# Sharing four shift matrices between two engines, and a fp32 eviction moved from VectorE to ScalarE

## The chip, the cores and the metric

The kernel runs on one core of a Trainium2 chip, which has five instruction streams that run at the same time and meet through semaphores: TensorE (PE) for matrix products, VectorE (DVE), ScalarE (ACT) and GpSimd (POOL) for elementwise work, SyncE (SP) for most of the transfers. The metric is the device time of one execution in microseconds. Before the change it is 2712.24 us, the median of three runs (2711.05 to 2712.44).

## What is computed

A token tower of four layers over 32 sequences of 128 tokens, width 256, 16 heads of 16, then one attention layer with rotary embedding, then eight experts with gathered tokens:

```python
for l in range(L):                                   # L = 4
    h = _layernorm(x, ln1_w[l], ln1_b[l])
    q, k, v = h @ wq[l], h @ wk[l], h @ wv[l]        # by heads
    attn = softmax(where(causal, q @ k.T * scale, -inf))
    x = x + (attn @ v) @ w_proj[l] + b_proj[l]
    h2 = _layernorm(x, ln2_w[l], ln2_b[l])
    x = x + relu(h2 @ w1[l] + b1[l]) @ w2[l] + b2[l]
h = x + rotary_attention(_layernorm(x))
out = h + experts(_layernorm(h))                     # gather, gelu, scatter-add
```

All products are made from values split into a high and a low 16-bit half, since the result must have fp32's accuracy.

## The kernel before, in words

**Steps and slots.** Groups of four sequences go through a pipeline. Step n works on three groups at once: A is the projections q, k, v of instance n, B the attention of instance n-1, C the output projection and the feed-forward part of instance n-2. There are 40 instances (8 groups by 4 layers, then 8 groups of the rotary layer), so the steps run from n = 0 to n = 41; n = 2 to 31 have all three parts of the tower's form, n = 32 and 33 have rotary projections (A) beside the tower's feed-forward part (C), and n = 34 to 40 belong to the rotary layer (n = 38 and 39 also gather the experts' weights, n = 40 the experts' first tokens, each by one indirect DMA a slot from GpSimd's queue). The function `walk` calls each engine's `step` in this order. A step has 16 slots, one attention unit of four heads each. Tables (A_TOWER, C_TOWER and so on) say in which slot which product of A and C is made; each engine goes through the slots in order, and its instructions run in the order in which they are written.

**One attention unit u, made over several slots.** TensorE makes the scores into ps_s (slot u-2, lines 742 and 745). VectorE takes the negated row maxima into negm (slot u-2, line 1082). The second product makes the transposed scores, from which the maximum must be taken per column: so ScalarE makes four shift matrices in the function `shifts` (slot u-1, line 627), each the mask plus one head's negm as a bias, and TensorE adds them by multiplying them with the identity (slot u, line 756) ahead of the product of keys and queries (line 757) into ps_st. ScalarE takes the exponential of ps_st into pr (slot u, line 656). GpSimd makes pr_lo, what the high half of pr leaves (line 531). TensorE multiplies both with the values in slot u+2 (lines 771 and 772), VectorE divides by the sums (o_hl, line 1090), GpSimd adds the two halves into cx (line 512).

**Other work in the same slots.** GpSimd computes the inverse deviations a_rs and c_rs of the layer norms (line 506) and adds the bias rows (line 516). VectorE normalises with them: a_x in slot 1, c_x in slot 6 (line 1004). A: evictions of q and k by ScalarE (line 646) and of their low halves by VectorE (line 1116; rotary: lines 1124, 1130 and 1097). C: transposes of cx (slots 2 and 3, line 815), output projection (slots 4 and 5, line 826), transposes of c_x (slot 7, line 831), the first feed-forward product in eight pieces, two a slot, in slots 8 to 11 (line 879), the second in slots 12 to 15 (line 888). Two PSUM banks ps_c take turns in C; a bank is given back by c_free.

**The first feed-forward product before the change.** For each piece j ScalarE evicts the bank by Relu straight into the high half hid (line 676), VectorE evicts the same bank by another instruction into act32 in fp32 (line 1172) and then takes the low half as act32 minus the high half (line 1176). The bank is free when VectorE's eviction is done. The experts are made in another way already: ScalarE makes act32 (line 707), then copies it to the high half (line 710).

## Time and profile before

| | before |
|---|---|
| median of the runs | 2712.24 us |
| profiled execution | 2708.1 us |
| its span, first to last instruction | 2706.3 us |
| PE busy | 84% |
| DVE busy | 71% |
| ACT busy | 62% |
| POOL busy | 47% |
| shift matrices on ACT, 2560 | 812.2 us |
| fp32 evictions on DVE (line 1172), 256 | 188.1 us |

The busy time of an engine is the time in which it had an instruction at work. It doesn't say what bounds the kernel: for that one needs the chain of waits and, stretch by stretch, what ended each engine's idle time. In the timeline each line gives the start in us from the span's start, how long the instruction or the run of equal instructions took, engine, line of the kernel, what it writes and reads, its shape, how many, and in brackets how long the engine stood idle before it and which instruction ended that.

### The profile page before, as it was taken

What the parts mean: (1) busy time and instruction counts of PE and PEld (TensorE: products, weight loads), DVE (VectorE), ACT (ScalarE), POOL (GpSimd) and SP (SyncE); (2) the same over time, 40 slices, a digit from 0 to 9 for tenths busy, and PEclk for the clock granted to TensorE, in tenths of its full rate; (3) what the DMA queues carried; (4) which work ended last, traced back from release to release, by engine and by line L of the source; (5) the groups of instructions that cost most, each with busy time, mean ns of one, the idle gap of its engine ahead of it and who ended that gap; (6) DMA issues with size and microseconds to landing.
All of it is one profiled execution on the core that took longest, in us unless ns stands there. A gap on an engine that the chain in (4) does not pass through costs nothing.

```text
span 2706.3 us, 66440 instructions
## 1 busy us (share of the span) xinstructions
PE 2269.2 (84%) x22224; PEld 1666.2 (62%) x22224; DVE 1918.8 (71%) x3691; ACT 1677.0 (62%) x4110; POOL 1278.1 (47%) x1533
## 2 busy tenths in 40 slices
PE   3788989988888999888899989888888666667996
PEld 1566667766666666666666666666655444455764
DVE  3777777777777777777777777677777666565653
ACT  0666766656666766666666656666655556567652
POOL 4454445444454444444554444445444334574443
PEclk8899999999999999999999999999999888789998
DMA  6322322223222323422222343222222234333441
GB/s 152 91 56 57 72 58 54 48 64 84 49 48 57 71 55 57 100 49 49 49 48 56 71 72 64 49 49 48 48 48 48 63 72 100 64 92 127 137 135 42
DMA packets 174596, 186.30 MB, mean 69 GB/s; under 512 B 38161, under 2 KB 146577, under 8 KB 174225
## 3 DMA queue, kind: packets, MB, share of 16 engines
q1 hardware_dynamic: 167056, 164.77, 28.1%
q0 software_dynamic: 7168, 16.92, 2.1%
q8 instruction: 192, 3.15, 0.5%
q14 instruction: 180, 1.47, 0.2%
HBM read 129.20 MB, written 52.43 MB: 67 GB/s over the span
## 4 chain that ended last, share of the span: by engine, by line
PE 51%; DVE 19%; issue 14%; DMA 6%; ACT 4%; POOL 4%; DVEq 1%; SPq 1%; ACTq 0%; POOLq 0%
PE ps_c L879 13%; PE ps_c L888 12%; PE ps_a L804 4%; DVE negm L1082 3%; PE ps_a L785 3%; DVE a_x L1004 3%; DMA out_dram<-ks,e_idx 3%; PE ps_s L742 3%; PE ps_s L745 3%; PE ps_st L757 3%; PE ps_st L756 3%; PE ps_c L826 2%; DVE x L1204 2%; DVE c_x L1004 1%; ACT shift L627 1%
## 5 line engine op out<-in xcount | busy, mean ns | idle before, releaser
L531 POOL TENSOR_TENSOR pr_lo<-pr 128x512 f16<-128x512 f32 x640 | 693.5, 1084 | 1104.2 <-ACT pr L656 1088.7
L627 ACT ACTIVATE shift<-mask_ts,negm 128x128 bf16<-128x128 bf16 x2560 | 812.2, 390 | 243.0 <-DVE negm L1082 242.2
L1082 DVE TENSOR_REDUCE negm<-ps_s 128x4 f32<-128x512 f32 x640 | 437.3, 684 | 266.2 <-PE ps_s L745 265.7
L656 ACT ACTIVATE pr<-ps_st 128x512 f32<-128x512 f32 x640 | 371.7, 581 | 106.1 <-PE ps_st L757 106.0
L756 PE MATMUL ps_st<-ident,shift 128*128 128x128 bf16 x2560 | 372.7, 226 | 75.5 <-ACT shift L627 75.5
L879 PE MATMUL ps_c<-c_xt,w1s 128*128 128x512 f16 x1728 | 402.3, 383 | 7.9 <-DVE act L1172 4.8
L757 PE MATMUL ps_st<-qs,ks 128*128 128x128 f16 x2560 | 372.7, 225 | 3.8 <-issue 3.6
L888 PE MATMUL ps_c<-w2s,hid 128*128 128x256 f16 x3072 | 356.2, 272 | 0.7 <-issue 0.3
L756 PEld LDWEIGHTS ps_st<-ident,shift 128*128 128x128 bf16 x2560 | 257.4, 101 | 124.1 <-ACT shift L627 88.4
L742 PE MATMUL ps_s<-mask_ts,ident 128*128 128x512 bf16 x640 | 255.6, 399 | 67.6 <-DMA ks<-stack_d 53.4
L888 PEld LDWEIGHTS ps_c<-w2s,hid 128*128 128x128 f16 x3072 | 290.6, 98 | 34.7 <-DVE hid L1176 0.5
L757 PEld LDWEIGHTS ps_st<-qs,ks 128*128 128x128 f16 x2560 | 259.3, 101 | 42.1 <-issue 6.2
L879 PEld LDWEIGHTS ps_c<-c_xt,w1s 128*128 128x128 f16 x1728 | 159.8, 98 | 184.3 <-issue 7.3
L745 PE MATMUL ps_s<-ks,qs 128*128 128x256 f16 x1280 | 255.9, 283 | 0.0
L1172 DVE TENSOR_SCALAR act<-ps_c,b1c 128x512 f32<-128x512 f32 x256 | 188.1, 747 | 87.3 <-ACT hid L676 87.3
L676 ACT ACTIVATE hid<-ps_c,b1c 128x512 f16<-128x512 f32 x256 | 175.7, 687 | 94.7 <-PE ps_c L879 88.3
L771 PE MATMUL ps_o<-vs,pr 128*128 128x33 f16 x2560 | 214.6, 179 | 23.1 <-DVE o_hl L1090 20.5
L804 PE MATMUL ps_a<-a_xt,wa 128*128 128x512 f16 x768 | 191.1, 386 | 43.3 <-DVE qk_hl L1116 38.5
L771 PEld LDWEIGHTS ps_o<-vs,pr 128*128 128x128 bf16 x2560 | 189.9, 98 | 40.1 <-issue 15.9
L772 PE MATMUL ps_o<-vs,pr_lo 128*128 128x33 f16 x2560 | 211.5, 178 | 0.0
L516 POOL TENSOR_TENSOR x<-x,row 128x256 f32 (+1 forms) x256 | 191.5, 748 | 0.0
L1204 DVE SCALAR_TENSOR_TENSOR x<-ps_c,x 128x512 f32 (+1 forms) x144 | 99.2, 689 | 121.9 <-PE ps_c L888 94.7
(133 smaller groups left out, 3733.3 us busy)
## 6 DMA issues: line engine op xcount, KB each, us to landing
stack_d<-qk_hl SPq DMA_DIRECT2D x80, 512.0 KB, 2.8
qs<-stack_d SPq DMA_DIRECT2D x160, 256.0 KB, 5.0
ks<-stack_d SPq DMA_DIRECT2D x320, 128.0 KB, 4.8
raw_f<-in_L_tok_w_dram SPq DMA_DIRECT2D x8, 1024.0 KB, 5.8
raw_f<-in_L_ffn_W_dram SPq DMA_DIRECT2D x8, 1024.0 KB, 5.4
pr<-in_L_ffn_W_dram SPq DMA_DIRECT2D x7, 1024.0 KB, 6.4
out_dram<-x SPq DMA_DIRECT2D x8, 512.0 KB, 6.9
tokens_d<-c_x SPq DMA_DIRECT2D x4, 512.0 KB, 6.2
```

The costliest lines, as they stand in the source:

```text
L531: nc.gpsimd.tensor_tensor(pr_lo[:, s % 4].rearrange("p h t -> p (h t)"), flat, hi_view(flat), ALU.subtract).then_inc(p_lo, 1)
L627: last = nc.scalar.activation(shift[:, u % 2, h, :], mask_ts[:, :], ACT.Identity, bias=negm[:, u % 4, h:h + 1])
L656: nc.scalar.activation(pr[:, s % 4], ps_st[s % 2][:], ACT.Exp, scale=SCORE).then_inc(p_exp, 1)
L742: mm(dst[:], ident16[:], mask_ts[:, :].unsqueeze(1).broadcast_to([P, 4, T]), start=True, stop=False)
L745: last = mm(dst[:, 2 * z:2 * z + 2, :], qs[:, pi, p, tok(bb)], ks[:, pi, p, :, tok(bb)], start=False, stop=z == 1)
L756: mm(dst[:, h, :], shift[:, u % 2, h, :], ident16[:], start=True, stop=False)
L757: last = mm(dst[:, h, :], ks[:, pb, p, h % 2, tok(bb)], qs[:, pb, p, tok(bb)], start=False, stop=True)
L771: mm(dst, hi_view(pr[:, u % 4, h, :]), v, start=True, stop=False)
L804: last = mm(ps_a[:, :], w, a_xt[:, kt, hx, :], start=z == 0, stop=z == len(terms) - 1)
L879: last = mm(bank[:, :], w[:, hw, kt, P * j:P * j + P], c_xt[:, kt, hx, :], start=z == 0, stop=z == len(terms) - 1)
L888: last = mm(bank[:, D * i:D * i + D], hid[:, hx, kt, T * bb:T * bb + T], w[:, hw, kt, :], start=z == 0, stop=z == len(terms) - 1)
L1082: V.tensor_reduce(negm[:, u % 4, :], ps_s[u % 2][:], AX_X, ALU.max, negate=True).then_inc(mx, 1)
```

## The change

Two edits. The third and fourth of a unit's shift matrices are no longer made by two ScalarE instructions but by one addition on GpSimd with a semaphore of its own, placed at the head of each slot, so ahead of that slot's pr_lo; TensorE waits for it between the second and the third head. And the first feed-forward product is evicted once, by ScalarE in fp32, and its high half is a second ScalarE instruction that reads this fp32 copy; VectorE only takes the low half.

```diff
--- before.py
+++ after.py
@@ -63,6 +63,7 @@
 NCH = E * CAP // P
 HOT = 256
 EPS = 1e-5
+HA = 2
 WS = 16.0
 LOADS_A, LOADS_C = 7 * 16, 5 * 16
 STACK_Q, STACK_K = 4 * 16, 8 * 16
@@ -227,7 +228,7 @@
     r_sum, r_hi, r_lo = sem("r_sum"), sem("r_hi"), sem("r_lo")
     st_out = sem("st_out")
     st_q, st_k = sem("st_q"), sem("st_k")
-    shifted = sem("shifted")
+    shifted, shifted_p = sem("shifted"), sem("shifted_p")
     s_ready, mx, st_ready, p_exp, p_lo, pv = sem("s_ready"), sem("mx"), sem("st_ready"), sem("p_exp"), sem("p_lo"), sem("pv")
     o_rec, o_free, o_ctx = sem("o_rec"), sem("o_free"), sem("o_ctx")
     c_stat, c_mvs, c_ves, c_rstd, c_xn = sem("c_stat"), sem("c_mvs"), sem("c_ves"), sem("c_rstd"), sem("c_xn")
@@ -520,9 +521,20 @@
                                     bass.IndirectOffsetOnAxis(ap=e_idx[:, e, ch:ch + 1].bitcast(U32), axis=0)
                                     ).then_inc(m_x[e % 2], 16)
 
+        def shifts(i, u):
+
+            pool.wait_ge(mx, i * UNITS + u + 1)
+            wait(pool, st_ready, i * UNITS + u - 1)
+            nc.gpsimd.tensor_tensor(shift[:, u % 2, HA:4, :], mask_ts[:, :].unsqueeze(1).broadcast_to([P, 4 - HA, T]),
+                                    negm[:, u % 4, HA:4].unsqueeze(2).broadcast_to([P, 4 - HA, T]), ALU.add).then_inc(shifted_p, 1)
+
         def step(n, par, ga, gc, la, lc, A, B, C, prep):
             b, c = n - 1, n - 2
             for s in range(SLOTS):
+                if B and s < SLOTS - 1:
+                    shifts(b, s + 1)
+                elif A and s == SLOTS - 1:
+                    shifts(n, 0)
                 if B:
 
                     pool.wait_ge(p_exp, b * UNITS + s + 1)
@@ -571,6 +583,7 @@
                         pool.wait_ge(a_ready, ua(INST - 1, True) + 2)
                     expert_rows(s // (CAP // P), s % (CAP // P))
 
+        pool.wait_ge(s_init, 2)
         walk(pool, step)
 
         rows = out[0:MB].rearrange("b t d -> (b t) d")
@@ -623,7 +636,7 @@
 
                 act.wait_ge(mx, i * UNITS + u + 1)
                 wait(act, st_ready, i * UNITS + u - 1)
-                for h in range(4):
+                for h in range(HA):
                     last = nc.scalar.activation(shift[:, u % 2, h, :], mask_ts[:, :], ACT.Identity, bias=negm[:, u % 4, h:h + 1])
                 last.then_inc(shifted, 1)
 
@@ -673,7 +686,10 @@
                     else:
                         if j == 0:
                             act.wait_ge(s_bias_c, lc * 3 + 3)
-                        nc.scalar.activation(hid[:, 0, j, :], bank[:, :], ACT.Relu, bias=b1c[:, j:j + 1]).then_inc(c_hi, 1)
+                        wait(act, c_lo, c * KF + max(j - 1, 0))
+                        nc.scalar.activation(act32[:, j % 2, :], bank[:, :], ACT.Relu, bias=b1c[:, j:j + 1]).then_inc(c_free, 1)
+                        act.wait_ge(c_free, uc(c, False) + k + 1)
+                        nc.scalar.activation(hid[:, 0, j, :], act32[:, j % 2, :], ACT.Copy).then_inc(c_hi, 1)
 
                 if prep == "x" and s == X_SLOT:
                     split_hi(0, 0, e_raw2_0)
@@ -753,6 +769,8 @@
                 wait(pe, p_exp, b * UNITS + u - 1)
                 for h in range(4):
                     p = 2 * quad + h // 2
+                    if h == HA:
+                        pe.wait_ge(shifted_p, b * UNITS + u + 1)
                     mm(dst[:, h, :], shift[:, u % 2, h, :], ident16[:], start=True, stop=False)
                     last = mm(dst[:, h, :], ks[:, pb, p, h % 2, tok(bb)], qs[:, pb, p, tok(bb)], start=False, stop=True)
                 last.then_inc(st_ready, 1)
@@ -1161,18 +1179,17 @@
                             dve.wait_ge(s_row1, c * GB + 2 * j + 2)
                         residual(bank, gc, j, WS * WS if C == "t" else WS)
                         continue
+                    if kind == "f1":
+                        continue
                     order = k + 1 if k < 2 else k - 1
                     dve.wait_ge(c_hi, hc(c, C != "t") + order)
                     if kind == "ct":
                         V.tensor_tensor(cxt[:, j, 1, :], bank[:, :], cxt[:, j, 0, :], ALU.subtract).then_inc(c_free, 1)
                     elif kind == "t":
                         V.tensor_tensor(c_xt[:, j, 1, :], bank[:, :], c_xt[:, j, 0, :], ALU.subtract).then_inc(c_free, 1)
-                    else:
-                        wait(dve, c_lo, c * KF + max(j - 1, 0))
-                        V.tensor_scalar(act32[:, j % 2, :], bank[:, :], b1c[:, j:j + 1], 0.0, ALU.add, ALU.max).then_inc(c_free, 1)
                 for k, kind, j in c_uses(C, s):
                     if kind == "f1":
-                        dve.wait_ge(c_free, UC + k + 1)
+                        dve.wait_ge(c_hi, hc(c, False) + k - 1)
                         V.tensor_tensor(hid[:, 1, j, :], act32[:, j % 2, :], hid[:, 0, j, :], ALU.subtract).then_inc(c_lo, 1)
                 if C in ("t", "e") and s in (LN_C_SLOT - 1, LN_C_SLOT):
                     j = s - (LN_C_SLOT - 1)
```

## Rows read from the trace of the kernel before

**Rows 1.** The page, part 4: the chain that ended last, share by engine

```profile
PE 51%; DVE 19%; issue 14%; DMA 6%; ACT 4%; POOL 4%; DVEq 1%; SPq 1%; ACTq 0%; POOLq 0%
```

**Rows 2.** The waits: who waited for whom, us, times, longest us

```profile
PE ps_st L756 <- ACT shift L627: 75.5, 87, 4.0
...
PE ps_c L815 <- POOL cx L512: 25.9, 29, 1.4
```

**Rows 3.** Timeline of PE in an ordinary step, slots 2 to 7

```profile
914.85 0.23 PE L756 MATMUL ps_st<-ident,shift 128*128 128x128 bf16 x1 [0.79 <-ACT shift L627]
...
917.08 0.63 PE L815 MATMUL ps_c<-cst,cx 128*128 128x128 f32 x4 [0.98 <-POOL cx L512]
...
920.83 0.23 PE L756 MATMUL ps_st<-ident,shift 128*128 128x128 bf16 x1 [1.13 <-ACT shift L627]
...
922.57 1.47 PE L826 MATMUL ps_c<-wp,cxt 128*128 128x256 f16 x12 [0.49 <-DVE cxt L1167]
...
933.31 1.09 PE L831 MATMUL ps_c<-cst,c_x 128*128 128x128 f32 x8 [0.35 <-DVE c_x L1004]
```

**Rows 4.** Timeline of POOL in the same step, slots 0 to 6

```profile
914.07 1.02 POOL L506 TENSOR_TENSOR a_rs<-a_ve,half 128x4 f32<-128x4 f32 x1
915.43 1.04 POOL L531 TENSOR_TENSOR pr_lo<-pr 128x512 f16<-128x512 f32 x1 [0.34 <-ACT pr L656]
916.43 0.50 POOL L512 TENSOR_TENSOR cx<-o_hl 128x128 f32<-128x128 f32 x1
916.90 0.77 POOL L516 TENSOR_TENSOR x<-x,row 128x256 f32 x1
917.63 1.08 POOL L531 TENSOR_TENSOR pr_lo<-pr 128x512 f16<-128x512 f32 x1
...
930.11 1.02 POOL L506 TENSOR_TENSOR c_rs<-c_ve,half 128x4 f32<-128x4 f32 x1
931.10 1.04 POOL L531 TENSOR_TENSOR pr_lo<-pr 128x512 f16<-128x512 f32 x1
```

**Rows 5.** The page, part 5 (mean ns of one after the comma), and ACT in slot 3

```profile
L627 ACT ACTIVATE shift<-mask_ts,negm 128x128 bf16<-128x128 bf16 x2560 | 812.2, 390 | 243.0 <-DVE negm L1082 242.2
...
919.50 1.28 ACT L627 ACTIVATE shift<-mask_ts,negm 128x128 bf16<-128x128 bf16 x4 [1.16 <-DVE negm L1082]
```

**Rows 6.** Timeline of DVE: slots 1 and 6 of the same step, slot 1 of step 36

```profile
915.46 3.41 DVE L1004 TENSOR_SCALAR a_x<-x,a_mv,a_rs 128x256 f32 x4
...
931.16 2.09 DVE L1004 TENSOR_SCALAR c_x<-x,c_mv,c_rs 128x256 f32 x4 [0.21 <-POOL c_rs L506]
...
2203.26 1.80 DVE L1004 TENSOR_SCALAR a_x<-x,a_mv,a_rs 128x256 f32 x4
```

**Rows 7.** Timeline of ACT in an expert, one piece and the next

```profile
2519.84 0.69 ACT L707 ACTIVATE act<-ps_c,e_b1c 128x512 f32<-128x512 f32 x1
...
2521.10 0.67 ACT L707 ACTIVATE act<-ps_c,e_b1c 128x512 f32<-128x512 f32 x1
```

**Rows 8.** Timeline of ACT in the ordinary step, exponentials of slots 10 and 11

```profile
946.13 0.58 ACT L656 ACTIVATE pr<-ps_st 128x512 f32<-128x512 f32 x1
...
949.81 0.57 ACT L656 ACTIVATE pr<-ps_st 128x512 f32<-128x512 f32 x1
```

**Rows 9.** Timelines of PE and DVE in step 17, slots 10 to 12

```profile
1067.13 2.76 PE L879 MATMUL ps_c<-c_xt,w1s 128*128 128x512 f16 x12 [0.22 <-DVE act L1172]
...
1082.84 2.07 DVE L1036 TENSOR_SCALAR w1s<-raw_f,lnw 128x1024 f16<-128x1024 f32 x2
```

**Rows 10.** Timelines of PE and DVE in step 32, slots 9 to 11

```profile
1988.52 2.76 PE L879 MATMUL ps_c<-c_xt,w1s 128*128 128x512 f16 x12 [2.10 <-DVE act L1172]
...
1990.24 1.53 DVE L1097 TENSOR_TENSOR qk_hl<-raw_f,qk_hl 128x512 f16<-128x512 f32 x1
```

**Rows 11.** Timeline of POOL in step 40, its first pr_lo and its end

```profile
2421.20 1.04 POOL L531 TENSOR_TENSOR pr_lo<-pr 128x512 f16<-128x512 f32 x1 [6.17 <-ACT pr L656]
...
2456.29 0.46 POOL L512 TENSOR_TENSOR cx<-o_hl 128x128 f32<-128x128 f32 x1
```

## The prediction

> **What bounds the kernel now.** I read first the chain that ended last: over the whole span half of it is TensorE, a fifth VectorE, and ScalarE and GpSimd hold 4% each [rows 1]. So neither engine that the change loads or relieves is the bound on average, and the question is in which slots of a step they end a wait. The list of waits names two that touch this change: TensorE for ScalarE's shift matrices, 75.5 us in 87 waits, and for GpSimd's sum of contexts, 25.9 us in 29 [rows 2]. Then I read one ordinary tower step (910 to 968 us) engine by engine. In its slots 8 to 15 TensorE never stops: there the feed-forward products alone fill it. Its idle time is in slots 1 to 7; five rows show what ended most of it [rows 3]: 0.79 us for the shift matrices (slot 2), 0.98 for GpSimd's sum (slot 2), 1.13 for the shift matrices (slot 4), 0.49 and 0.35 for VectorE. GpSimd has no gap at all between 915.43 and 918.68 us [rows 4]. So the stretch in which ScalarE is late is also the stretch in which GpSimd has a queue, and that decides this change.
>
> **The change, part by part.**
> *ScalarE loses two of four shifts a unit.* Four take 1.28 us where one takes 0.39, so they start (1.28 - 0.39) / 3 = 0.30 apart [rows 5], and two take 0.69: 0.59 less. Hidden where TensorE is full, it can be worth something in slots 2 and 4 only, if the other two matrices come no later.
>
> *GpSimd gains one 128x256 addition a unit, ahead of the unit's low half (pr_lo).* No row shows this instruction. Bounds: its pr_lo of 512 elements takes 1.04 us and cannot be beaten by more than half (0.52); that same 1.04 is the upper end [rows 4]. The fp32 additions of 128 and 256 elements take 0.50 and 0.77 [rows 4], so about 0.23 us plus 2.1 ns an element; pr_lo, which like the new addition mixes one fp32 operand with 16-bit ones, gives (1.04 - 0.23) / 512 = 1.6 ns an element beyond the same 0.23, so 0.63 for 256. I take s = 0.65, near to that and below the 0.77 of the fp32 row.
> By the Trainium skill (GPSIMD Engine Reference, Elementwise — side-by-side cycle accounting), two inputs cost about 2.6 cycles an element at 1.2 GHz, an estimate of 0.55 us for 256 elements; with the fixed 0.23 from the rows it would be 0.78, and the sum below 16 us more.
>
> Worked through the ordinary step (GpSimd's queue in program order; it is free at 915.09, after the inverse deviation a_rs [rows 4]): shift of unit 2 until 915.74, pr_lo 916.75, cx 917.22, row sum 917.95, shift of unit 3 until 918.60, pr_lo 919.65, row sum 920.38, shift of unit 4 until 921.03. TensorE's product of unit 4, now at 920.83 [rows 3], gets its first two heads earlier and its last two at 921.08; one pair of products and one pair of weights of 0.11 us a head later it goes on at 921.30, then 0.65 for the scores and 0.2 for the values: 922.15. The projection behind it, which started at 922.57 because it waited for ScalarE and VectorE [rows 3], can start there: their part is ready at about 921.7, since ScalarE's shift now ends 0.59 us earlier. Gain 0.42 us; it falls by 3 x (s - 0.65), because three shifts lie on that queue. In slot 7 a part is given back. VectorE's four c_x normalisations start when c_rs is there; today one pr_lo holds the first, the other three follow, 2.09 us [rows 6]. Now the shift comes between: the first waits for the shift, the second for pr_lo, and the end is s - 0.33 = 0.32 later counted from c_rs. TensorE waits for that end (the 0.35 us of slot 7 [rows 3]). Net for an ordinary step: -0.42 + 0.32 = **-0.10 us**, plus 4 x (s - 0.65). Tower steps of this form: 27 (n = 2 to 31 without the three that prepare the projection's weights), -2.7 us.
>
> On the shared access: today each of four a_x normalisations, 3.41 us together [rows 6], ends about 0.15 us after one of the four GpSimd instructions from 915.43 on [rows 4], while in step 36 the same four take 1.80 us [rows 6]. The two engines take turns by whole instructions. By the Trainium skill (SBUF — State Buffer, Who interferes with whom) it is an exclusive lock held for a whole instruction; the trace agrees. For a_x this is harmless: a short shift takes the place of a second pr_lo among the four, and a_x ends near 918.1, before 918.87.
>
> *ScalarE's second pass over the first feed-forward product.* Each of 256 products has now a Relu into fp32 and a copy. The experts do just this: from one activation to the next 1.26 us [rows 7]. A slot with two products then holds 2 x 1.26, two shifts (0.59) and the exponential (0.58 [rows 8], of which the next instruction overlaps 0.1): 3.59 us. A slot lasts 3.68 [rows 8]. So it fits, by 0.09 us, and is taken at nothing. If it didn't fit, it would be ScalarE's excess in 2 slots of each of 32 steps.
>
> *VectorE loses 256 evictions (line 1172: 188.1 us busy in all by the profile's table, 0.73 each).* In the ordinary step these lie beside a full TensorE: nothing. In the three steps that prepare the feed-forward weights behind them (n = 9, 17 and 25), VectorE is late: TensorE waits 0.22 us for the eviction, and the scaling of w1 starts only at 1082.84 behind it [rows 9]; 1 us each, -3. In the two steps that carry rotary projections and feed-forward at once (n = 32 and 33), TensorE waits 2.10 us for an eviction, and the last low half of K, with which the way over DRAM begins, is written at 1990.24 behind three pairs of them [rows 10]. Counting VectorE's queue without them, but with the wait for ScalarE's copy, I get 2.8 us earlier for each: -5.5.
>
> *The steps behind the tower.* In n = 34 to 37, -1 in all (ScalarE's 0.59 in slots 2 to 4 against more turns at the shared access, 0.3 a step). In n = 38 to 40 GpSimd also issues indirect DMAs, one a slot, and has a queue: between 2421.20 and 2456.29 it stands still for hardly 0.9 us [rows 11]. There 15 additions of 0.67 less 0.9 of gap lie on the path: +9.1. In 38 and 39 the transfer of K hides most; 2.8 for both. Tail +11.9. The first attention step: -0.5.
>
> **Sum.** -2.7 - 3 - 5.5 - 1 - 0.5 + 11.9 = -0.8 us. The profiled execution took 2708.1 (span 2706.3 and 1.8 around it), 4.1 below the median of the runs; I add the difference to the median, 2712.2 - 0.8 = 2711.4, say 2711. In terms of s, 0.65 being taken: 0.07 us more on the addition is 27 x 0.28 + 15 x 0.07 = 8.6 us. At 0.52 the kernel comes to 2695, at 1.04 to 2759.
>
> **The rivals.**
> *The addition is slow and GpSimd's queue paces slots 2 to 5 (slower).* It decides from s = 0.70 on, where the sum passes +5.4. For it: the repeated operands (one matrix over two heads, one number over 128 columns) have no like on GpSimd here, and nothing says that 16-bit operands help when they are repeated. Against: pr_lo reads a strided 16-bit view without harm. At 0.77, as the fp32 row sum: +0.38 x 27 - 10 + 13.7 = +14, 2726; at 1.04 2759.
> *GpSimd keeps up (faster).* If the addition is under 0.6, or the wait for it is covered by the two heads that come first, most of ScalarE's 0.59 passes: at 0.55, 27 x -0.5 - 10 + 10.3 = -13, 2699. For it: the 0.79 and 1.13 us of the ordinary step, 31 times, are 60 of the 75.5 us that TensorE waits for shifts [rows 2, 3]. Against: the full queue of [rows 4].
> *ScalarE becomes the bound of the feed-forward slots.* If its copy cost 0.1 us more there than in the experts, both products of slots 10 and 11 slip by 0.1 each, less the 0.09 of room: 0.2 us a step, +7 us, 2718. It also would be seen as TensorE waiting for c_free.
> *The change does nothing that can be seen*: that is the forecast itself, as a balance of terms of 10 us on either side, not as an absence of effects.
>
> **How the numbers follow.** Forecast, gains and costs balance: 0.36, own range 2702 to 2720. GpSimd keeps up: 0.28. Slow addition: 0.31. ScalarE the bound: 0.05. The range goes from s = 0.52 (2695) to about s = 0.87 (2739), which leaves out half of the slow case above 0.8 and little below. A measurement of this kernel can tell about 0.2%, 5.4 us, from no change. Of the forecast 0.28 lies within it and the rest is split; with the rivals that makes faster 0.33, same 0.29, slower 0.38.
>
> **What would show it.** The addition's own mean (0.65) decides most: look at it first. In an ordinary step: TensorE's 0.79 us in front of the slot 2 product grows (to about 1.7, now for GpSimd), the 0.98 for cx shrinks, the 1.13 becomes less, the 0.49 goes; slots 8 to 15 stay without a gap and 3.68 us each. The four c_x take some 2.5 us. Steps 32 and 33 lose the 2.10 us wait. From 2420 us on, GpSimd is the chain and the stretch to the last pr_lo is 9 us longer. I am wrong if the addition is not between 0.6 and 0.7, if a feed-forward slot lasts longer than 3.7 us, or if the tail grows by less than 5.

## The result, and the profile after

| | before | after |
|---|---|---|
| median of the runs | 2711.8 us (4 runs) | 2732.7 us (2727.7 to 2735.3, 4 runs) |
| ratio to before | | 1.0078, 95% interval 1.0062 to 1.0094 |
| profiled execution, its span | 2708.1, 2706.3 us | 2727.7, 2725.8 us |
| PE, DVE, ACT, POOL busy | 84, 71, 62, 47% | 84, 66, 54, 61% |

Forecast was 2711 and "no change"; the kernel became 20.9 us slower, inside the range of 2695 to 2739. On a second chip it was 2733.0 against 2708.2 (below). The profiled execution is the fastest of the four, 5 us under their median. The page after, from its parts 1, 4 and 5:

```profile
PE 2289.2 (84%) x22224; PEld 1680.7 (62%) x22224; DVE 1807.3 (66%) x3435; ACT 1477.8 (54%) x3086; POOL 1669.5 (61%) x2173
...
PE 56%; DVE 14%; issue 12%; POOL 7%; DMA 5%; ACT 3%; DVEq 1%; SPq 1%; POOLq 0%; ACTq 0%
...
L774 PE MATMUL ps_st<-ident,shift 128*128 128x128 bf16 x2560 | 390.8, 228 | 97.0 <-POOL shift L528 84.5
L528 POOL TENSOR_TENSOR shift<-mask_ts,negm 128x256 bf16<-128x256 bf16 x640 | 422.9, 661 | 71.7 <-DVE negm L1100 63.8
```

Two things are to be seen. The new addition takes 0.66 us on average, and TensorE stands still for 97.0 us in front of the shift matrices' products, 84.5 us of it for GpSimd, where it waited 75.5 us for ScalarE [rows 2]; GpSimd's part of the chain has gone from 4 to 7% [rows 1]. No single line there says where 20 us went. For that one goes step by step. Below, step n runs from ScalarE's first eviction of V in step n to that in step n + 1; all numbers are of profiled executions:

| stretch | before | after | again, other chip | change (the two) | forecast |
|---|---|---|---|---|---|
| up to step 1 | 68.1 | 63.9 | 68.6 | -4.2, +0.5 | 0 |
| step 1 | 54.8 | 57.7 | 60.5 | +2.9, +5.7 | -0.5 |
| 24 ordinary tower steps | 1420.6 | 1423.5 | 1422.0 | +2.9, +1.4 | -2.4 |
| 6 steps with weights (n = 8, 9, 16, 17, 24, 25) | 395.8 | 400.0 | 398.0 | +4.2, +2.2 | -3.3 |
| n = 32, 33 | 139.2 | 138.0 | 137.8 | -1.2, -1.4 | -5.5 |
| n = 34 to 37 | 234.3 | 240.3 | 239.8 | +6.0, +5.5 | -1.0 |
| n = 38, 39 | 108.2 | 109.8 | 112.3 | +1.6, +4.1 | +2.8 |
| from there to the end | 285.3 | 292.7 | 292.5 | +7.4, +7.2 | +9.1 |

(The first stretch varied from 63.9 to 70.3 us between all kernels of this study, and for the changed kernel between 63.9 and 68.6, so nothing is read from it.) Each stretch from step 1 to n = 37 came out above the forecast.

The timelines of PE, POOL and DVE in the same ordinary step as [rows 3, 4, 6] (it starts 0.32 us later in this execution), slots 2 to 7:

```profile
914.58 0.23 PE L774 MATMUL ps_st<-ident,shift 128*128 128x128 bf16 x1 [0.20 <-ACT shift L640]
...
916.40 0.23 PE L774 MATMUL ps_st<-ident,shift 128*128 128x128 bf16 x1 [1.42 <-POOL shift L528]
...
917.99 0.63 PE L833 MATMUL ps_c<-cst,cx 128*128 128x128 f32 x4 [0.57 <-POOL cx L513]
...
919.26 0.23 PE L774 MATMUL ps_st<-ident,shift 128*128 128x128 bf16 x1 [0.42 <-POOL shift L528]
...
921.04 0.22 PE L774 MATMUL ps_st<-ident,shift 128*128 128x128 bf16 x1
...
922.39 1.47 PE L844 MATMUL ps_c<-wp,cxt 128*128 128x256 f16 x12
...
933.73 1.09 PE L849 MATMUL ps_c<-cst,c_x 128*128 128x128 f32 x8 [0.95 <-DVE c_x L1022]
...
929.93 1.02 POOL L507 TENSOR_TENSOR c_rs<-c_ve,half 128x4 f32<-128x4 f32 x1
930.92 0.61 POOL L528 TENSOR_TENSOR shift<-mask_ts,negm 128x256 bf16<-128x256 bf16 x1
931.49 1.09 POOL L543 TENSOR_TENSOR pr_lo<-pr 128x512 f16<-128x512 f32 x1
932.54 0.66 POOL L528 TENSOR_TENSOR shift<-mask_ts,negm 128x256 bf16<-128x256 bf16 x1
...
930.98 2.69 DVE L1022 TENSOR_SCALAR c_x<-x,c_mv,c_rs 128x256 f32 x4 [0.21 <-POOL c_rs L507]
```

The early slots went nearly as foreseen: in slot 2 0.79 grew to 0.20 + 1.42 and 0.98 shrank to 0.57; in slot 4 the 1.13 in front of unit 4 (921.04) and the 0.49 in front of the projection (922.39) are gone. The 0.42 at 919.26 belongs to slot 3: it is a new wait for GpSimd, between the second and the third head of unit 3, that the forecast didn't have. The projection starts 0.50 us earlier than before, counted from the start of the step; 0.42 was forecast. The c_x slot did not go as foreseen. The four normalisations take 2.69 us and TensorE waits 0.95 for them instead of 0.35. Three GpSimd instructions come in a row here, not two: the shifts of units 7 and 8 with a pr_lo between them. Taken one by one, the four normalisations last 0.70, 1.12, 0.70 and 0.40 us, and each of the first three ends about 0.15 us after one of these GpSimd instructions; before the change they lasted 1.12, 0.40, 0.40 and 0.40. One tile's view of c_x shows the same for all steps (min/median/max ns, then who waited: us, times):

```profile
L1022 DVE TENSOR_SCALAR c_x<-x,c_mv,c_rs x144: 399/698/1262, 144.4 to 2293.9; 128x256 f32 x112, 128x256 f32<-128x256 f32 x32
...
  PE ps_c L849: 32.1, 32
```

and before the change:

```profile
L1004 DVE TENSOR_SCALAR c_x<-x,c_mv,c_rs x144: 398/403/1132, 146.9 to 2283.7; 128x256 f32 x112, 128x256 f32<-128x256 f32 x32
...
  PE ps_c L831: 11.8, 30
```

The median normalisation went from 0.40 to 0.70 us, and TensorE's wait behind them from 11.8 to 32.1 us. In the rotary steps it is worse. The same tile in the stretch from 2080 to 2320 us with step 36's own row of the timeline, before, and then the tile after:

```profile
L1004 DVE TENSOR_SCALAR c_x<-x,c_mv,c_rs x16: 400/402/691, 2106.2 to 2283.7; 128x256 f32 x16
...
2225.57 1.66 DVE L1004 TENSOR_SCALAR c_x<-x,c_mv,c_rs 128x256 f32 x4
```

```profile
L1022 DVE TENSOR_SCALAR c_x<-x,c_mv,c_rs x16: 399/899/1262, 2110.4 to 2293.9; 128x256 f32 x16
```

The timelines of DVE and POOL in step 36 show four GpSimd instructions back to back. The first ends just before the normalisations begin, the other three lie under them; together the normalisations take 3.11 us where they took 1.66:

```profile
2231.71 3.11 DVE L1022 TENSOR_SCALAR c_x<-x,c_mv,c_rs 128x256 f32 x4
...
2231.08 0.61 POOL L528 TENSOR_TENSOR shift<-mask_ts,negm 128x256 bf16<-128x256 bf16 x1
2231.65 1.04 POOL L543 TENSOR_TENSOR pr_lo<-pr 128x512 f16<-128x512 f32 x1
2232.65 0.66 POOL L528 TENSOR_TENSOR shift<-mask_ts,negm 128x256 bf16<-128x256 bf16 x1
2233.27 1.08 POOL L543 TENSOR_TENSOR pr_lo<-pr 128x512 f16<-128x512 f32 x1
```

TensorE's next product of A, which waits for the work that VectorE has queued behind c_x, in step 36 before and after (timelines of PE):

```profile
2228.48 1.37 PE L804 MATMUL ps_a<-a_xt,raw_a 128*128 128x512 f16 x4 [1.99 <-DVE raw_f L1124]
```

```profile
2236.08 1.04 PE L822 MATMUL ps_a<-a_xt,raw_a 128*128 128x512 f16 x4 [3.31 <-DVE raw_f L1142]
```

In steps 34, 35 and 37 this wait has the same two lengths to 0.01 us. In the kernel with units 7 and 8 on ScalarE (below) it is 1.83 to 1.99.

**The granted clock.** Of the 24 ordinary steps, 4 ran before the change with a mean granted clock under 0.98; after it 13, and 12 on the other chip. Three stretches of 2 us in the early slots of step 14 (length, busy us of PE, PEld, DVE, ACT, POOL, then the granted clock), after:

```profile
856.80:858.80 2.00, 1.02 (x15) 0.78 (x15) 1.88 (x5) 1.26 (x3) 2.00 (x4) 0.98 0.00 0
858.80:860.80 2.00, 1.67 (x12) 1.53 (x13) 1.76 (x3) 0.52 (x2) 2.00 (x4) 0.50 0.00 0
860.80:862.80 2.00, 2.00 (x21) 1.60 (x20) 1.50 (x3) 1.21 (x5) 2.00 (x4) 0.67 0.00 0
```

In the first stretch TensorE was busy for 1.02 of 2 us. In the second its clock was at the lower of its two levels, 1.2 GHz, throughout (0.50), and in the third for about two thirds of the time (0.67). Before the change the mean of this step is 1.00. Taking only the steps that had a full clock before: the 10 that lost it are 0.72 us longer than before on average, and the 10 that kept it 0.19 us shorter (other chip: 8 steps +0.65, 12 steps -0.11). So where the clock held, an ordinary step came out near the forecast (-0.10), though by other terms than those forecast (below).

### The profile page after: what moved, and what is told of

Same layout as the page of the kernel before. It is cut to its first block, busy times and chain, and to the rows that moved or that the text cites. A ratio compares the mean times of both kernels' runs of the same rounds, so it can differ in the third digit from the quotient of the medians.

```text
span 2725.8 us, 66319 instructions
## 1 busy us (share of the span) xinstructions
PE 2289.2 (84%) x22224; PEld 1680.7 (62%) x22224; DVE 1807.3 (66%) x3435; ACT 1477.8 (54%) x3086; POOL 1669.5 (61%) x2173
## 4 chain that ended last, share of the span: by engine, by line
PE 56%; DVE 14%; issue 12%; POOL 7%; DMA 5%; ACT 3%; DVEq 1%; SPq 1%; POOLq 0%; ACTq 0%
PE ps_c L897 13%; PE ps_c L906 12%; PE ps_a L822 4%; PE ps_a L803 4%; PE ps_st L774 3%; PE ps_st L775 3%; PE ps_s L758 3%; PE ps_s L761 3%; DMA out_dram<-ks,e_idx 2%; DVE c_x L1022 2%; DVE negm L1100 2%; POOL shift L528 2%; PE ps_c L844 2%; DVE x L1221 2%; PE ps_st L906 1%
## 5 line engine op out<-in xcount | busy, mean ns | idle before, releaser
L543 POOL TENSOR_TENSOR pr_lo<-pr 128x512 f16<-128x512 f32 x640 | 680.4, 1063 | 604.1 <-ACT pr L669 603.5
L640 ACT ACTIVATE shift<-mask_ts,negm 128x128 bf16<-128x128 bf16 x1280 | 438.6, 391 | 249.1 <-DVE negm L1100 247.6
L774 PE MATMUL ps_st<-ident,shift 128*128 128x128 bf16 x2560 | 390.8, 228 | 97.0 <-POOL shift L528 84.5
L528 POOL TENSOR_TENSOR shift<-mask_ts,negm 128x256 bf16<-128x256 bf16 x640 | 422.9, 661 | 71.7 <-DVE negm L1100 63.8
L775 PE MATMUL ps_st<-qs,ks 128*128 128x128 f16 x2560 | 391.6, 228 | 7.0 <-issue 7.0
L1193 DVE TENSOR_TENSOR hid<-act,hid 128x512 f16<-128x512 f32 x256 | 203.9, 796 | 208.6 <-ACT hid L692 208.6
L513 POOL TENSOR_TENSOR cx<-o_hl 128x128 f32<-128x128 f32 x320 | 154.1, 482 | 106.6 <-DVE o_hl L1108 102.5
L690 ACT ACTIVATE act<-ps_c,b1c 128x512 f32<-128x512 f32 x256 | 175.5, 686 | 51.9 <-PE ps_c L897 51.9
```

The lines of the kernel that those rows point to most:

```text
L528: nc.gpsimd.tensor_tensor(shift[:, u % 2, HA:4, :], mask_ts[:, :].unsqueeze(1).broadcast_to([P, 4 - HA, T]), negm[:, u % 4, HA:4].unsqueez ...
L543: nc.gpsimd.tensor_tensor(pr_lo[:, s % 4].rearrange("p h t -> p (h t)"), flat, hi_view(flat), ALU.subtract).then_inc(p_lo, 1)
L640: last = nc.scalar.activation(shift[:, u % 2, h, :], mask_ts[:, :], ACT.Identity, bias=negm[:, u % 4, h:h + 1])
L774: mm(dst[:, h, :], shift[:, u % 2, h, :], ident16[:], start=True, stop=False)
L775: last = mm(dst[:, h, :], ks[:, pb, p, h % 2, tok(bb)], qs[:, pb, p, tok(bb)], start=False, stop=True)
```

## The experiments

Twelve runs were made, of eleven kernels: one is the change again, and one was measured twice. Each was timed in five rounds beside the kernel before on the same chip, which took 2705.2 to 2709.8 us there; the changes below are the difference of the medians, and the interval is that of the ratio. Theory A is mainly that the loss comes from VectorE and GpSimd taking turns at c_x, plus the additions that lie on the path in the last steps. The rivals are named where they stand.

| kernel | median us | to before, us | ratio, 95% interval |
|---|---|---|---|
| first edit alone | 2787.4 | +80.1 | 1.0281 to 1.0308 |
| second edit alone | 2694.8 | -12.4 | 0.9939 to 0.9967 |
| both, units 7 and 8 on ScalarE | 2702.1 | -5.1 | 0.9964 to 0.9986 |
| both, units 2 to 4 on ScalarE | 2739.0 | +31.8 | 1.0107 to 1.0136 |
| the change again | 2733.0 | +24.8 | 1.0078 to 1.0104 |
| both, GpSimd in the tower only | 2709.6 | +1.4 | 0.9998 to 1.0017 |
| both, GpSimd at units 2 to 4 of the tower only | 2685.2, again 2681.6 | -22.9, -28.2 | 0.9888 to 0.9928, 0.9883 to 0.9913 |
| second edit and two idle additions a step | 2729.5 | +21.4 | 1.0059 to 1.0092 |
| first edit alone, not at units 9 to 12 | 2754.3 | +44.5 | 1.0154 to 1.0182 |
| both, GpSimd at unit 4 of the tower only | 2680.5 | -29.4 | 0.9880 to 0.9910 |
| first edit alone, not at units 9 to 13 | 2728.4 | +23.1 | 1.0078 to 1.0112 |

### Each edit alone

The first edit alone is the changed kernel with the old eviction. This is ScalarE's part; VectorE's fp32 eviction and the wait of its low half are put back too:

```diff
-                        wait(act, c_lo, c * KF + max(j - 1, 0))
-                        nc.scalar.activation(act32[:, j % 2, :], bank[:, :], ACT.Relu, bias=b1c[:, j:j + 1]).then_inc(c_free, 1)
-                        act.wait_ge(c_free, uc(c, False) + k + 1)
-                        nc.scalar.activation(hid[:, 0, j, :], act32[:, j % 2, :], ACT.Copy).then_inc(c_hi, 1)
+                        nc.scalar.activation(hid[:, 0, j, :], bank[:, :], ACT.Relu, bias=b1c[:, j:j + 1]).then_inc(c_hi, 1)
```

> Only the first edit: GpSimd makes two of a unit's four shift matrices, the first feed-forward product is evicted as before (ScalarE into 16 bits, VectorE into fp32). Theory A (GpSimd's new instruction is the whole loss, and the other edit gives a few us back): slower than the changed kernel or as slow, ratio to before 1.008 to 1.012, 2734 to 2744 us. Rival B (ScalarE, 3.6 of 3.68 us full in slots 8 to 11, is the loss): close to before, 2708 to 2716 us.

The second edit alone has ScalarE make all four matrices. From here on the kernels differ in the units whose third and fourth matrix GpSimd makes, one list for the tower and one for the rotary layer; this is how (the semaphore's counts follow from the lists):

```diff
+POOL_T, POOL_R = (), ()
...
+    def on_pool(kind, u):
+        return u in (POOL_R if kind == "r" else POOL_T)
...
-                for h in range(HA):
+                for h in range(HA if on_pool(kind, u) else 4):
```

> Only the second edit: ScalarE evicts the first feed-forward product in fp32 and copies its high half; all four shift matrices stay on ScalarE, whose slots with two products now hold 4 shifts, 4.2 us of work in 3.68 us. Theory A: the wait of 2.10 us in steps 32 and 33 goes, but ScalarE is too full in slots 10 and 11 (0.5 us over in each, 30 steps, part of it absorbed in slot 12): 2710 to 2735 us, so this edit needs the first one. If ScalarE's excess is absorbed wholly: 2703 to 2709 us. Rival B, in which this edit alone makes the loss: 2740 us or more.

Both sets of expectations missed. The first edit alone costs 80 us, where 2734 to 2744 or 2708 to 2716 us was expected; the second gives 12 us, more than any theory had. Both together give +24.8, where the sum of the two would be +67.7. The second edit alone could have lost in slots 10 and 11, where ScalarE has more work than fits. These slots do last 4.12 us there (ScalarE's exponentials of step 15 start at 944.54, 948.66 and 952.78) instead of 3.68, but TensorE has no gap in them, so the excess is absorbed. What the first edit meets without the second is in the timelines of DVE and POOL in the feed-forward slots of its step 15:

```profile
970.05 2.13 DVE L1191 TENSOR_TENSOR hid<-act,hid 128x512 f16<-128x512 f32 x2
972.10 0.68 DVE L1097 TENSOR_REDUCE negm<-ps_s 128x4 f32<-128x512 f32 x1
972.70 1.39 DVE L1187 TENSOR_SCALAR act<-ps_c,b1c 128x512 f32<-128x512 f32 x2
974.01 2.12 DVE L1191 TENSOR_TENSOR hid<-act,hid 128x512 f16<-128x512 f32 x2
...
972.85 0.61 POOL L528 TENSOR_TENSOR shift<-mask_ts,negm 128x256 bf16<-128x256 bf16 x1 [1.23 <-DVE negm L1097]
974.16 1.43 POOL L543 TENSOR_TENSOR pr_lo<-pr 128x512 f16<-128x512 f32 x1 [0.70 <-ACT pr L669]
```

Two low halves, which VectorE reads from and writes to SBUF, take 2.1 us; in the kernel before they take 1.28 in the same slots. The mean over all low halves is 1.04 us where it was 0.69. The eviction from PSUM is as long as before (0.74 us each by this page, 0.75 before), and the maximum too. So a slot's work on VectorE grows past a slot's length: from one maximum to the next it is 3.96 us (972.10 to 976.06), where a slot lasted 3.68. VectorE becomes a bound of the feed-forward slots, and TensorE, which had no gap there, now waits for it, longest in this step for a low half (timeline of PE):

```profile
981.15 0.50 PE L903 MATMUL ps_c<-w2s,hid 128*128 128x256 f16 x3 [0.63 <-DVE hid L1191]
```

With the second edit two evictions a slot are gone from VectorE, and TensorE has no gap in these slots of step 15. The low half is longer there too (0.80 us mean after), but most of that is not the additions' doing: with the second edit alone it is 0.77. By the Trainium skill (SBUF — State Buffer, Who interferes with whom) an operation of VectorE with two inputs in SBUF contends with a GpSimd operation that reads SBUF, and the later one waits for the whole of the other. The trace agrees: the low half, with two inputs in SBUF, went from 0.69 to 1.04 us, and the eviction, whose data is in PSUM, stayed at 0.74.

### Which units: the c_x slots or the early slots

> The changed kernel, but units 7 and 8 have all four shift matrices made by ScalarE: the two GpSimd additions that lie between c_rs and the end of the four c_x normalisations are gone. If the turns that VectorE takes with GpSimd there are the main loss (c_x took 2.69 us for 2.09 before in an ordinary step, 3.11 for 1.66 in step 36): c_x back at 2.1 and 1.7 us, 0.5 us less a tower step and over 1 us a rotary step, 2711 to 2718 us. If the queue in slots 2 to 4 is the main loss: 2726 to 2731 us.

> The changed kernel, but units 2, 3 and 4 have all four shift matrices made by ScalarE, so GpSimd's queue behind a_rs is as before and TensorE's waits in slots 2 to 4 too. If the turns at c_x are the main loss, this loses the 0.5 us that slot 4 gained and keeps c_x late: 2728 to 2738 us. If the longer wait of TensorE in slot 2 is the main loss (in the profile the granted clock falls to 0.5 for some 3 us behind it in more steps than before): 2716 to 2724 us.

Taking GpSimd off units 7 and 8 (its additions in slots 6 and 7) brings the kernel from 25 us above the kernel before to 5 us below; 2711 to 2718 was theory A's figure and 2702.1 is better still. The tile's view of c_x in that kernel:

```profile
L1031 DVE TENSOR_SCALAR c_x<-x,c_mv,c_rs x144: 399/403/1177, 148.8 to 2267.5; 128x256 f32 x112, 128x256 f32<-128x256 f32 x32
...
  PE ps_c L858: 11.6, 29
```

Both numbers are those of the kernel before. Taking it off units 2 to 4 instead gives 2739.0, 7 us more than the change itself, so the early slots carry a gain, not the loss. Theory A had 2728 to 2738 there and missed by 1 us; the rival, that the longer wait in slot 2 is the loss, had 2716 to 2724 and falls.

### The turns by themselves, and the steps behind the tower

The change once more, as the anchor of this batch:

> The changed kernel once more, on the chip of this batch, as the anchor for the others: both theories expect 0.6 to 1.0% above the kernel before, some 2724 to 2734 us where the one before takes 2707.

It came as expected (2733.0). Then GpSimd in the tower only:

```diff
+POOL_T, POOL_R = (0, 1, 2, 3, 4, 5, 6, 7, 8, 9, 10, 11, 12, 13, 14, 15), ()
```

> The changed kernel, but GpSimd makes the two matrices only in the tower's 32 steps; in the eight steps behind them ScalarE makes all four. Theory A (places: each addition costs what it meets in its own slot): the stretch from the last step's projection of V on was 7.4 us longer after the change, and steps 34 to 39 were 7.6 longer, so 10 to 15 us below the changed kernel, 2713 to 2720. Rival C (the granted clock: the tower's steps lose because it falls more often, and the rest is small): within 4 us of the changed kernel.

It is 23 us below the anchor where 10 to 15 was expected, so rival C falls (the clock still fell in 13 ordinary steps of this kernel). In profiled executions against the anchor: n = 34 to 37 take 232.1 instead of 239.8 us, n = 38 and 39 109.2 instead of 112.3, the tail 283.0 instead of 292.5. What is left is a tower in which the gains (second edit, unit 4) and the losses (c_x, step 1, the clock) cancel.

Then the second edit with two additions a step whose result nobody reads (and one more before the first step):

```diff
+    nobody = sb("nobody", [P, 2, T], BF16)
...
+            if u in (7, 8):
+                pool.wait_ge(mx, i * UNITS + u + 1)
+                pool.wait_ge(shifted_p, i * 2 + u - 6)
+                nc.gpsimd.tensor_tensor(nobody[:, :, :], mask_ts[:, :].unsqueeze(1).broadcast_to([P, 2, T]),
+                                        half[:, 0:2].unsqueeze(2).broadcast_to([P, 2, T]), ALU.add).then_inc(shifted_p, 1)
```

> The second edit alone, all matrices on ScalarE, plus one GpSimd addition of the same shape ahead of each of units 7 and 8, in every step, into a buffer that nobody reads. Theory A (turns: an addition between VectorE's c_x normalisations costs by itself, whoever uses its result): 0.6 us in 31 tower steps and 1 to 1.5 in the steps behind, 2716 to 2726, against 2694.8 without. Rival D (units 7 and 8 lost because their own matrices came late): nobody waits for these, so 2693 to 2700.

2729.5 us. Each against the kernel before on its chip, this is 34 above the second edit alone (+21.4 and -12.4): more than theory A's 2716 to 2726, and far from rival D's 2693 to 2700. The tile's view of c_x, and the timelines of POOL and DVE in step 28:

```profile
L1039 DVE TENSOR_SCALAR c_x<-x,c_mv,c_rs x144: 400/698/1262, 147.3 to 2304.6; 128x256 f32 x112, 128x256 f32<-128x256 f32 x32
...
  PE ps_c L866: 33.1, 32
...
1739.69 0.61 POOL L537 TENSOR_TENSOR nobody<-mask_ts,half 128x256 bf16<-128x256 bf16 x1
1740.27 1.09 POOL L558 TENSOR_TENSOR pr_lo<-pr 128x512 f16<-128x512 f32 x1
1741.32 0.65 POOL L537 TENSOR_TENSOR nobody<-mask_ts,half 128x256 bf16<-128x256 bf16 x1
...
1739.76 2.69 DVE L1039 TENSOR_SCALAR c_x<-x,c_mv,c_rs 128x256 f32 x4 [0.21 <-POOL c_rs L516]
```

Two additions that no one waits for bring back the 2.69 us and the 0.698 us median to the digit. So the loss at units 7 and 8 is the turns, and not that the units' own matrices come late. The 24 ordinary steps take 1434.7 us against 1420.1, which is 0.61 each; the six steps with weights take 8.0 more (397.9 against 389.9), n = 32 and 33 4.5 (139.3 against 134.8), n = 34 to 39 5.8.

### A version that keeps the gain

> Both edits, but GpSimd makes the two matrices only for units 2, 3 and 4 of the tower's steps. Theory A: only there does TensorE wait for ScalarE's matrices. Steps at full clock with those units on GpSimd and units 7 and 8 on ScalarE were 0.84 us below the kernel before, and putting units 2 to 4 back cost 0.54: 27 x 0.5 to 0.84 below the second edit alone (2694.8), so 2672 to 2682. Rival C (three additions on a full queue lengthen the wait in slot 2, the clock falls, and the gain is gone): 2690 to 2700.

> Both edits, GpSimd makes the two matrices of unit 4 alone, in tower steps. The prediction put the whole gain of the early slots at unit 4 (TensorE waited there 1.13 us for ScalarE's matrices and 0.49 for VectorE behind it) and none at unit 2. Theory A: so it stays: as good as units 2 to 4 or a little better, since the queue ahead of it is shorter by two additions, 2678 to 2687. Rival F (slot 2 carries half of the gain: before the product of unit 2 and the contexts behind it TensorE waited 0.78 + 0.98 us, and with units 2 to 4 on GpSimd 0.20 + 1.07 + 0.61): 2688 to 2694.

> Both edits, GpSimd for units 2 to 4 in the tower, once more beside the one with unit 4 alone: its first measurement spread from 2673 to 2692. Both theories expect 0.8 to 1.1% below the kernel before, some 2678 to 2688.

Units 2 to 4 gave 2685.2 and then 2681.6 us, unit 4 alone 2680.5: the same within the runs. The first value is just above theory A's 2672 to 2682 and below rival C's range; with unit 4 alone rival F falls. PE in the ordinary step 15 of the kernel with unit 4 alone:

```profile
906.58 0.23 PE L783 MATMUL ps_st<-ident,shift 128*128 128x128 bf16 x1 [0.79 <-ACT shift L649]
...
908.81 0.83 PE L842 MATMUL ps_c<-cst,cx 128*128 128x128 f32 x4 [0.81 <-POOL cx L521]
...
924.72 1.09 PE L858 MATMUL ps_c<-cst,c_x 128*128 128x128 f32 x8 [0.36 <-DVE c_x L1031]
```

The waits of 1.13 and 0.49 us [rows 3] are gone, as in the changed kernel, and the one behind c_x is back at 0.36. Its 24 ordinary steps take 1408.0 us, 0.50 each less than with the second edit alone. With the one with units 2 to 4 this is the fastest kernel of the study, 1.05% below the kernel before, with 32 of the 640 additions.

### Why the first edit alone costs 80 us

The first edit alone, with units 9 to 12 and then 9 to 13 on ScalarE (lists without them):

> The first edit alone (VectorE evicts as before), but in the slots with first feed-forward products, units 9 to 12, ScalarE makes all four matrices. Theory A: the first edit alone took 80 us more than the kernel before because VectorE's low half of the product takes turns with two GpSimd instructions instead of one (1.04 us mean against 0.69), and VectorE is full in those slots; without them what is left is the changed kernel's cost of 33 to 38 us over the second edit alone, on top of 2707: 2738 to 2746. Rival E (the loss of the first edit alone lies where VectorE's queue is late for other reasons, in slots 2 to 7): 2765 to 2788.

> As the run before with the first edit alone off units 9 to 12 (2754 us, 1.68% above the kernel before), but unit 13 is on ScalarE too. In that run one pair of VectorE's low halves in a step was still long: 2.56 us against 1.28, beside GpSimd's addition for unit 13; the three pairs before it were back at 1.28. Theory A: that pair is what kept it above the 33 to 38 us that the first edit costs on top of the second one: 2740 to 2748 now (1.1 to 1.4% above the kernel before). Rival E (the rest lies elsewhere): 2751 to 2757.

The first gave +44.5 us, 8 above theory A's range and 11 under rival E's. In its step 15 three of four pairs of low halves are back at 1.28 us, and one is not, beside the addition for unit 13 (timelines of DVE and POOL):

```profile
959.39 1.28 DVE L1200 TENSOR_TENSOR hid<-act,hid 128x512 f16<-128x512 f32 x2
...
963.08 2.56 DVE L1200 TENSOR_TENSOR hid<-act,hid 128x512 f16<-128x512 f32 x2
...
963.04 0.62 POOL L537 TENSOR_TENSOR shift<-mask_ts,negm 128x256 bf16<-128x256 bf16 x1
963.61 1.49 POOL L552 TENSOR_TENSOR pr_lo<-pr 128x512 f16<-128x512 f32 x1
```

With unit 13 off too it is +23.1 us, lower than the 2740 to 2748 that was expected (what the missing 12 us are isn't settled) and far from rival E's 2751 to 2757, and the groups of lines give the low half the mean of before, 0.69 us:

```profile
L1200 DVE TENSOR_TENSOR hid<-act,hid 128x512 f16<-128x512 f32 x256 | 166.8, 693 | 0.0
```

So five of sixteen additions a step make 57 of the 80 us, and VectorE's low halves lengthen and shorten with them (1.04, 0.84 and 0.69 us mean in the three kernels).

## Why the prediction was wrong, point by point

- **The addition's own time (s = 0.65): right.** 0.661 us mean, median 0.612; the rival "slow addition" falls. By the Trainium skill (GPSIMD Engine Reference, Elementwise — side-by-side cycle accounting) two inputs cost about 2.6 cycles an element, and the estimate from it with the fixed 0.23 us was 0.78; the trace has less. The mean is above the median because it is itself held where VectorE is at work (1.6 us three times in step 1, on either chip).
- **The early slots, -0.42 us a step, all at unit 4: right in place, near in size.** In the step shown it was 0.50. Unit 4 alone gives -0.50 a step against the second edit alone, units 2 to 4 -0.41 and -0.47. These are means over all 24 ordinary steps; in those that kept the clock unit 4 alone gives -0.64 (-0.60 against the kernel before, and the second edit alone +0.04).
- **c_x, +0.32 us: this step failed.** It priced "the first waits for the shift, the second for pr_lo", two GpSimd instructions in a row. There are three: unit 8's maxima are ready by then, so its shift follows pr_lo at once, and a third normalisation waits too (0.70 us instead of 0.40). From the start of c_rs to the end of c_x it was 3.14 us and is 3.74: +0.60, and +0.61 in the experiment that made nothing else. The forecast had -0.42 + 0.32 = -0.10; over the means of all steps the two terms make +0.1 to +0.2. Where the clock held, the gain's excess (-0.64) covers this, which is why those steps came out near -0.10; where it fell, nothing did. In n = 32 and 33 two idle additions beside c_x cost 2.2 us a step, in the steps with weights 1.3: the forecast had the turns at 0.3 there too, or not at all. Added up, it had about 10 us for the turns at c_x (0.32 in 27 steps, 0.3 in four), and the two idle additions cost 33 us between the profiled executions (14.6 + 8.0 + 4.5 + 5.8) and 34 between the medians; taking GpSimd off units 7 and 8 gave back 30. The 23 us between are as large as the whole miss (-0.8 forecast, +20.9 measured). The other misses, below, go both ways and about cancel.
- **n = 34 to 37, -1: failed in sign,** +5.5 to +6.0. The prediction knew the turns there ("more turns at the shared access, 0.3 a step") and mis-sized them: c_x went from 1.66 to 3.11 us in step 36, VectorE's rotary work queues behind it, and TensorE's wait for that work went from 1.99 to 3.31 us: 1.32 a step, 5.3 in four steps. That isn't all paid: with units 7 and 8 on ScalarE this wait is back, but the four steps take 237.3 us, 3.0 less than with the change. The a_x normalisations, which the forecast called harmless, did get shorter in the ordinary steps (3.31 to 2.68 us mean for the four), but in n = 34 to 37 they went from 1.83 to 2.57. Whether that costs anything isn't known: with units 2 to 4 on ScalarE they took 2.04, and the four steps still 239.9 us. Without additions behind the tower these steps take 231.8 to 232.4 us in four profiled executions (236.0 in that of the second edit alone, for no reason found), with them and the second edit 237.3 to 240.3.
- **The granted clock: not in the sum.** 8 to 10 ordinary steps lost it, at some 0.7 to 0.9 us each over those that kept it: 6 to 9 us. It fell in 8 to 13 of the 24 steps in each kernel that has both edits and unit 4 on GpSimd, and in 4 to 6 in the four kernels (the one before among them) without unit 4 on GpSimd. But kernels with the fall gained all the same (unit 4 alone: 10 steps), so it is a price on the gain, not the loss. This is a comparison of steps; no run held the clock and left the rest.
- **The second edit: right in its place, low in its size.** Forecast were -8.5 us, the medians say -12.4; its profiled execution was the slowest of six and shows only -5.8, so the split by stretches is rough. Beside a full TensorE nothing (1420.1 against 1420.6 us); in n = 32 and 33 -4.4 of -5.5, where TensorE's wait of 2.10 us [rows 10] is gone; in the three steps n = 9, 17 and 25 -2.5 of -3, and -3.4 more in the other three steps with weights, where nothing was forecast. In the changed kernel the additions take back 3 us of the first and 8 to 10 of the second. ScalarE doesn't become the bound: the changed kernel's slot 10 still lasts 3.67 us, from 947.25 to 950.92 (its fp32 evictions on ACT), and TensorE has no gap in slots 8 to 15. But the 0.09 us of room that the forecast had is not there: one eviction and its copy take 1.29 us (from 947.25 to 948.54) and not 1.26.
- **The tail, +9.1, and n = 38 and 39, +2.8: right.** +7.4 and +7.2 against the kernel before, +9.5 against the same kernel without those additions; +1.6 and +4.1. The mechanism holds too: in step 40 it takes 41.5 us from the start of the first pr_lo to the end of the last, where it took 32.6.
- **Step 1, -0.5: failed,** +2.9 to +5.7 with all units on GpSimd, +0.8 and -1.3 with units 2 to 4 only. It has no c_x. VectorE adds positions and scales weights there; GpSimd's additions beside them take up to 1.65 us. With units 7 and 8 on ScalarE the step still costs +3.7, with units 2 to 4 there +2.8, so the cost lies at other units; at which is open.
- **The balance.** The range reached up to 2739 for the sake of a slow addition, which did not come; that it held 2732.7 is luck. The true cost was the shared access: named in the prediction as a mechanism, with a price at c_x, but called harmless for a_x, counted two GpSimd instructions deep at c_x instead of three, and not counted in three of the six steps with weights and in n = 32 and 33. None of the three signs of being wrong that the prediction named came about (the addition outside 0.6 to 0.7 us, a feed-forward slot over 3.7 us, a tail that grows by less than 5): none of them looked at c_x, for which it expected some 2.5 us and 2.69 came.

Rows of the changed kernel for the point on the second edit, timelines of ACT in slots 10 and 11 of step 15 and of PE in step 32:

```profile
947.25 0.69 ACT L690 ACTIVATE act<-ps_c,b1c 128x512 f32<-128x512 f32 x1
...
948.54 0.69 ACT L690 ACTIVATE act<-ps_c,b1c 128x512 f32<-128x512 f32 x1
...
950.92 0.69 ACT L690 ACTIVATE act<-ps_c,b1c 128x512 f32<-128x512 f32 x1
...
1992.85 2.76 PE L897 MATMUL ps_c<-c_xt,w1s 128*128 128x512 f16 x12 [0.17 <-ACT act L690]
```

What stays open: how much of a fall of the clock in an ordinary step is due to the wait for the addition in slot 2, step 1's units, and why the turns at c_x cost 1.3 us in a step with weights, where the four normalisations are longer by 0.6 as in an ordinary one. In n = 32 and 33 they are longer by 1.4 (1.73 to 3.14 us with the idle additions), which is the larger part of the 2.2; the rest is open.

## What to carry to other kernels

Before work goes to GpSimd, list VectorE's instructions that work from SBUF to SBUF and are on the path in the same slots, and count how many GpSimd instructions will follow each other without a gap under them; here each one held one of VectorE's until it was done, whoever used its result. Place the offloaded work by slot, not everywhere: here 32 of 640 additions gave all of the early slots' gain, and those beside c_x and in the last steps made most of the loss. Two edits that load and relieve the same engine are not worth the sum of each alone.

## What the runs showed of the hardware that was not expected

- A GpSimd addition of 128x256 that adds fp32 numbers, each repeated over 128 columns, to 16-bit values takes 0.61 us undisturbed, 0.57 from start to start.
- Four normalisations of 128x256 in fp32 took 2.69 us under three GpSimd instructions of 0.61, 1.09 and 0.66 us and 3.11 under three of 1.04, 0.66 and 1.08; one took 0.40 us where no GpSimd instruction lay beside it. The wait goes both ways: pr_lo of 1.04 us took 1.43 and 1.49 beside VectorE's low halves.
- The same addition, made 640 times, cost 80 us (the first edit alone, 0.63 us mean); made 32 times, at unit 4 of the tower's steps, it brought the kernel 17 us further down than the second edit alone (-29.4 against -12.4).
